# Self-attention of a Perceiver block: the value product with the values stationary and its output made transposed

**Profiler page.** How to read it: one execution, slowest core, us unless ns; L and a number is a source line. 1 busy time by engine, 2 the same in 40 slices (tenths; PEclk the granted TensorE clock), 3 DMA queues, 4 the chain that set the end, 5 groups by cost and what they waited for, 6 DMA issues and landing times. The chain is left out here.

```text
span 792.9 us, 10499 instructions
## 1 busy us (share of the span) xinstructions
PE 762.3 (96%) x3766; PEld 636.1 (80%) x3766; DVE 495.2 (62%) x717; ACT 421.1 (53%) x701; POOL 322.5 (41%) x251
## 2 busy tenths in 40 slices
PE   4999999999999999999999979999899999999988
PEld 3887888888888888777787769998778888888876
DVE  5324444464455444898875898863434798989952
ACT  4536555455545554667515466652222487788830
POOL 2475454465545743599321339947002000000002
PEclk9999999999999999999999999999999999999999
DMA  8553322332323311461211050020006699999923
GB/s 320 172 140 99 91 95 80 107 107 84 101 81 107 106 54 46 167 224 43 107 38 69 1 212 1 1 106 2 1 1 209 252 342 407 369 371 378 388 87 113
DMA packets 25762, 112.63 MB, mean 142 GB/s; under 512 B 3440, under 2 KB 4720, under 8 KB 18288
## 3 DMA queue, kind: packets, MB, share of 16 engines
q1 hardware_dynamic: 23888, 105.69, 37.9%
q0 software_dynamic: 1824, 6.29, 2.3%
HBM read 105.68 MB, written 6.29 MB: 141 GB/s over the span
## 5 line engine op out<-in xcount | busy, mean ns | idle before, releaser
L755 DVE TENSOR_TENSOR partial_max<-partial_max,banks 128x512 f32<-128x512 f32 x60 | 41.2, 686 | 147.1 <-PE banks L461 147.1
L684 POOL TENSOR_TENSOR ctxT_lo<-ctxT,ctxT_hi 128x512 fp32r<-128x512 f32 x64 | 82.7, 1293 | 89.5 <-ACT ctxT_hi L567 89.4
L1001 DVE TENSOR_TENSOR piece_lo<-piece,piece_hi 128x2048 fp32r<-128x2048 f32 x48 | 109.0, 2287 | 11.9 <-ACT piece_hi L991 11.8
L684 POOL TENSOR_TENSOR ctx_lo<-ctx,ctx_hi 128x512 fp32r<-128x512 f32 x64 | 84.4, 1318 | 74.7 <-ACT ctx_hi L571 74.5
L459 PE MATMUL banks<-g_hi,ctxT_hi 128*128 128x512 f32 x256 | 100.9, 394 | 3.5 <-DVE g_lo L838 2.5
L991 ACT ACTIVATE piece_hi<-piece 128x2048 fp32r<-128x2048 f32 x48 | 91.9, 1919 | 23.0 <-DMA piece<-in_pieces 22.9
L504 PE MATMUL banks<-probsT_hi,ctx_hi 128*128 128x512 f32 x256 | 100.8, 394 | 0.6 <-issue 0.4
L460 PE MATMUL banks<-g_hi,ctxT_lo 128*128 128x512 f32 x256 | 100.6, 393 | 0.0
L461 PE MATMUL banks<-g_lo,ctxT_hi 128*128 128x512 f32 x256 | 100.4, 392 | 0.0
L506 PE MATMUL banks<-probsT_lo,ctx_hi 128*128 128x512 f32 x256 | 99.7, 390 | 0.0
L505 PE MATMUL banks<-probsT_hi,ctx_lo 128*128 128x512 f32 x256 | 99.6, 389 | 0.0
(11 more groups left out here) (245 smaller groups left out, 1760.0 us busy)
## 6 DMA issues: line engine op xcount, KB each, us to landing
piece<-in_pieces SPq DMA_DIRECT2D x54, 1024.0 KB, 7.1
ctxT<-in_ctxT SPq DMA_DIRECT2D x32, 512.0 KB, 3.7
ctx<-in_ctx SPq DMA_DIRECT2D x32, 512.0 KB, 3.3
w_qv<-in_W_qv SPq DMA_DIRECT2D x4, 1024.0 KB, 5.6
sorted_rows<-blank SPq DMA_DIRECT2D x8, 256.0 KB, 4.5
w_q<-in_Wq SPq DMA_DIRECT2D x1, 2048.0 KB, 7.4
w_o<-in_Wo SPq DMA_DIRECT2D x1, 2048.0 KB, 8.2
sorted_tokens<-sorted_rows POOLq DMA_DIRECT2D x2, 1024.0 KB, 7.1
```

The lines of the kernel that those rows point to most:

```text
L684: return pool.tensor_tensor(out, raw, hi.bitcast(F32), ALU.subtract)
L755: dve.tensor_tensor(part, part, ps[:, score_bank(n), :], ALU.max).then_inc(maxed, 1)
L1001: eng.tensor_tensor(lo[:, :, :], raw[:, :, :], hi[:, :, :].bitcast(F32), ALU.subtract).then_inc(self.lo_made[n % self.SLOTS], 1)
```

**Starting point.**

| | before |
|---|---|
| median of 3 runs | 794.1 us |
| the profiled execution, its own time | 794.72 us |
| its span in the trace | 792.9 us |
| PE busy | 762.3 us (96%) |
| DVE busy | 495.2 us (62%) |
| ACT busy | 421.1 us (53%) |
| POOL busy | 322.5 us (41%) |

**Reference program.**

```python
q = rotary((x @ Wq + bq).reshape(b, s, NQ, D))
k = rotary((x @ Wk + bk).reshape(b, s, NKV, D))
v = (x @ Wv + bv).reshape(b, s, NKV, D)
logits = einsum('bqhgd,bkhd->bhgqk', q.reshape(b, s, NKV, g, D), k) * scale
logits = where(causal, logits, -1e30)
w = softmax(logits, axis=-1)
out = einsum('bhgqk,bkhd->bqhgd', w, v).reshape(b, s, NQ * D)
return out @ Wo + bo
```

**Change tried.** The values are the stationary operand (64 columns), the transposed probabilities move, 256 columns at a time: the same head place of two pairs of heads. The first and the second head of each pair go to the lower and the upper 64 partitions of the output, which are two column halves of the array. The output is so made transposed, with the heads' dimensions on the partitions. Its scale, the inverse sums, is spread over partitions by a product of the sums, broadcast to 64 columns, with the identity; ScalarE brings it to SBUF, and VectorE multiplies. The units of two heads are taken two at a time for this (16 groups in place of 24 units). The transposes of the outputs are gone; ScalarE's and VectorE's splits of the output read SBUF. The transposed probabilities have four buffers, not two.

```diff
+    groups = [(u,) for u in range(SINGLE)] + [(u, u + 1) for u in range(SINGLE, AU, 2)]
...
-        def value(u):
...
-            for h in range(n):
-                i, col = head_place(u, h)
-                g = (first + h) // (HEADS // KV)
-                for k in range(t + 1):
-
-                    last = pe.matmul(ps[:, value_bank(u), h * P:(h + 1) * P], m.apt[u % 2][:, i, col + k * P:col + (k + 1) * P],
-                                     m.v[:, k, g * HD:g * HD + P], start=k == 0, stop=k == t)
+        def value(g):
...
+            pe.wait_ge(inv, last_unit + 1)
+            pairs = [(u, k) for u in groups[g] for k in range(0, units[u][2], 2)]
+            for a, (u, k) in enumerate(pairs):
+                for i in range(2):
+
+                    pe.matmul(ps[i * HD:(i + 1) * HD, value_bank(g), (2 + a) * P:(3 + a) * P],
+                              m.arl[:, u % 4, k + i:k + i + 1].to_broadcast([P, HD]), ident, start=True, stop=True)
+            pe.wait_ge(pt0, last_unit + 1)
+            pe.wait_ge(pt1, last_unit + 1)
+            for k in range(t + 1):
+                for i in range(2):
+
+                    out = ps[i * HD:(i + 1) * HD, value_bank(g), 0:2 * P].rearrange("p (a q) -> p a q", a=2)
+                    last = pe.matmul(out, m.v[:, k, own * HD:(own + 1) * HD], probs_of_group(g, i, k),
+                                     start=k == 0, stop=k == t)
             last.then_inc(valued, 1)
...
-            turn(u)
-            if u == AU - 1:
-                turn_out(0)
-                turn_out(1)
-            if u >= 3:
-                value(u - 1)
-        value(AU - 1)
+            turn(u)
+            if u >= 3 and u - 1 in ends:
+                value(group_of(u - 1))
+        value(AG - 1)
         pe.wait_ge(wo_lo, QT)
-        turn_out(2)
         for t in range(NT):
             pe.wait_ge(oT_lo, t + 1)
...
-            if t == 0:
-                turn_out(3)
-            else:
+            if t:
                 ln.tensor(pe, t - 1)
...
+        def spread_out(g):
+            t, first, _ = units[groups[g][0]]
+            act.wait_ge(valued, g + 1)
+            act.activation(m.aoT[t][:, first // 2:first // 2 + 2, :],
+                           ps[:, value_bank(g), 2 * P:4 * P].rearrange("p (a q) -> p a q", a=2), ACT.Copy).then_inc(spread, 1)
...
-            act.activation(m.aoTh[t % 2][:, :, :], out_turned(t), ACT.Copy).then_inc(oT_hi, 1)
+            act.activation(m.aoTh[t][:, :, :], m.aoT[t][:, :, :], ACT.Copy).then_inc(oT_hi, 1)
...
-            dve.tensor_tensor(m.ao[t][:, first * HD:(first + n) * HD].rearrange("p (i n) -> p i n", i=n),
-                              ps[:, value_bank(u), 0:n * P].rearrange("p (i n) -> p i n", i=n)[:, :, 0:HD],
-                              m.arl[:, u % 4, 0:n].unsqueeze(2).to_broadcast([P, n, HD]), ALU.mult).then_inc(out_made, 1)
+            dve.tensor_tensor(own, own, ps[:, value_bank(g), 0:2 * P].rearrange("p (a q) -> p a q", a=2),
+                              ALU.mult).then_inc(out_made, 1)
```

More of the change, by code:

```diff
@@ L193, in __init__ @@
         self.ap = [at(f"att_probs{s}", 191 + 4 * s, [P, 2, N]) for s in range(2)]
[L194 to L197, removed]
+        self.apt = [at(f"att_probsT{s}", kb, [P, 2, 2, N]) for s, kb in enumerate((199, 32))]
+        self.aoT = [at(f"att_outT{t}", kb, [P, QT, P]) for t, kb in enumerate((146, 150, 24, 28))]
+        self.aoTh = [at(f"att_outT_hi{t}", kb, [P, QT, P], F32R) for t, kb in enumerate((199, 203, 191, 195))]
+        self.aoTl = [at(f"att_outT_lo{s}", 146 + 4 * s, [P, QT, P], F32R) for s in range(2)]
         self.piece = [weight(f"piece{s}", kb, [P, 4, 512]) for s, kb in enumerate((82, 98, 114, 130, 50, 66))]
@@ L1018, in self_attention @@
         "qk_lo_made"))
-    v_ps, v_made, v_pad = sem("v_projected"), sem("v_made"), sem("v_padded")
+    v_ps, v_made, spread = sem("v_projected"), sem("v_made"), sem("att_inv_spread")
     scored, masked, bias_made, exped, bq_scaled = (sem(x) for x in (
@@ L1023, in self_attention @@
         "att_turned", "att_pt0_made", "att_pt1_made", "att_valued", "att_inv_made", "att_out_made"))
-    o_turned, oT_hi, oT_lo, wo_done, xb, x2 = (sem(x) for x in (
-        "out_turned", "outT_hi_made", "outT_lo_made", "wo_done", "x1_biased", "x2_made"))
+    oT_hi, oT_lo, wo_done, xb, x2 = (sem(x) for x in (
+        "outT_hi_made", "outT_lo_made", "wo_done", "x1_biased", "x2_made"))
     ln.summed_from(xb, wo_done, x2)
@@ L1036, in exps_through, with group_of @@
         return sum(n for _, _, n in units[:u + 1])
+    SINGLE = HEADS // 2
+    groups = [(u,) for u in range(SINGLE)] + [(u, u + 1) for u in range(SINGLE, AU, 2)]
+    AG = len(groups)
+    def group_of(u):
+        return u if u < SINGLE else SINGLE + (u - SINGLE) // 2
     def outputs_through(t):
-        return max(u for u in range(AU) if units[u][0] == t) + 1
+        return max(g for g in range(AG) if units[groups[g][0]][0] == t) + 1
     EARLY = 3
@@ L1046, in score_bank, with value_bank, turned_probs, probs_of_group @@
         return 0 if u < EARLY else u % 2 * 2
-    def value_bank(u):
-        return 7 if u < 2 else 6 + u % 2
+    def value_bank(g):
+        return 7 if g < 2 else 6 + g % 2
+    def turned_probs(u, i, w):
+        return m.apt[u // 2 % 2][:, u % 2, i, 0:w]
+    def probs_of_group(g, i, k):
+        t, first = units[groups[g][0]][0], groups[g][0]
+        if len(groups[g]) == 2:
+            return m.apt[first // 2 % 2][:, :, i, k * P:(k + 1) * P]
+        w = (t + 1) * P
+        return turned_probs(first, i, 2 * w).rearrange("p (a w) -> p a w", w=w)[:, :, k * P:(k + 1) * P]
     def rot_bank(j):
@@ L1058, in head_place @@
         t, _, n = units[u]
-        return k // (n // 2), k % (n // 2) * (t + 1) * P
+        return k % 2, k // 2 * (t + 1) * P
+    ends = {units_of[-1] for units_of in groups}
     tiles = [("k", c) for c in range(KV * HD // P)] + [("q", c) for c in range(QT)]
     pieces = s.pieces = Pieces(m, d, sem)
-    def out_turned(t):
-        return ps[:, t % 2 * 2:t % 2 * 2 + 2, :].rearrange("p a (c n) -> p (a c) n", c=4)
     def sync_program(sp):
@@ L1154, in turn @@
             last.then_inc(turned, 1)
-        def value(u):
-            t, first, n = units[u]
-            if u == 0:
-                pe.wait_ge(v_pad, 1)
+        def value(g):
+            t, first, _ = units[groups[g][0]]
+            own, last_unit = first // (HEADS // KV), groups[g][-1]
+            if g == 0:
                 pe.wait_ge(sined, 6)
-            elif u == 2:
+            elif g == 2:
                 pe.wait_ge(sined, len(tiles))
[L1163 to L1166, removed]
-            for h in range(n):
-                i, col = head_place(u, h)
-                g = (first + h) // (HEADS // KV)
-                for k in range(t + 1):
-                    last = pe.matmul(ps[:, value_bank(u), h * P:(h + 1) * P], m.apt[u % 2][:, i, col + k * P:col + (k + 1) * P],
-                                     m.v[:, k, g * HD:g * HD + P], start=k == 0, stop=k == t)
+            if g:
+                pe.wait_ge(out_made, max(g - 1, 1))
+            pe.wait_ge(inv, last_unit + 1)
[11 more added lines that the diff above has]
+                                     start=k == 0, stop=k == t)
             last.then_inc(valued, 1)
@@ L1211, in tensor_program @@
         value(1)
-        def turn_out(t):
-            if t >= 2:
-                pe.wait_ge(oT_lo, t - 1)
-            else:
[L1217 to L1222, removed]
         for u in range(2, AU):
@@ L1227, in tensor_program @@
             turn(u)
-            if u == AU - 1:
-                turn_out(0)
-                turn_out(1)
-            if u >= 3:
-                value(u - 1)
-        value(AU - 1)
+            if u >= 3 and u - 1 in ends:
+                value(group_of(u - 1))
+        value(AG - 1)
         pe.wait_ge(wo_lo, QT)
-        turn_out(2)
         for t in range(NT):
             pe.wait_ge(oT_lo, t + 1)
-            pe.wait_ge(out_made, AU)
+            if t == 2:
+                pe.wait_ge(out_made, AG)
             for c in range(QT):
-                last = product(pe, ps[:, 4 + t, :], (m.aoTh[t % 2][:, c, :], m.aoTl[t % 2][:, c, :]),
+                last = product(pe, ps[:, 4 + t, :], (m.aoTh[t][:, c, :], m.aoTl[t % 2][:, c, :]),
                                (m.woh[:, c, :], m.wol[:, c, :]), c == 0, c == QT - 1)
             last.then_inc(wo_done, 1)
-            if t == 0:
-                turn_out(3)
-            else:
+            if t:
                 ln.tensor(pe, t - 1)
@@ L1296, in move0 @@
             act.wait_ge(turned, u + 1)
-            if u >= 2:
-                act.wait_ge(valued, u - 1)
-            act.activation(m.apt[u % 2][:, 0, 0:w], ps[:, 4, 0:w], ACT.Copy).then_inc(pt0, 1)
+            if u >= 4:
+                act.wait_ge(valued, group_of(u - 4) + 1)
+            act.activation(turned_probs(u, 0, w), ps[:, 4, 0:w], ACT.Copy).then_inc(pt0, 1)
+        def spread_out(g):
```

(54 more changed lines are left out.)

**Forecast.** TensorE was taken to set the pace from 475 to 534 us; 43.6 us removed less 28.2 added sheds 15.4, some 6 taken off leaves about 9: 794.1 - 9 = 785 us, range 777 to 799.

**Effect.** The kernel needs nearly the same time, 0.23% more.

The changed kernel takes 795.95 us (median of 12 runs, 793.63 to 797.91) against 794.38 us before (12 runs): a ratio of 1.0023, 95% interval 1.0013 to 1.0034. It is slower by 1.6 us, where 9 us less was forecast.

What follows compares the result with a forecast made beforehand.

Steps and rivals of the forecast that it cites:

- The two column halves work at the same time: Value product and spreading on TensorE: both halves overlap, 28.2 us in place of 56.5; called the open point.
- A 256-column pass alone takes 254 ns: Value product on TensorE: a 256-column pass comes to about 254 ns, between 124 and 515 ns.
- The way to a slower kernel that was named: Value product and spreading: halves run in turn, 56.5 us for 43.6, giving 803 us; chance of slower 0.23.
- TensorE sheds 15.4 us: Value product and output transposes: 43.6 us removed, 28.2 us added if the column halves overlap.
- the spreading of the inverse sums: Added on TensorE: 128 passes of 128 columns, 124 ns each before any overlap of the halves.
- The change between whole and halved array costs something: On TensorE, every group must change array mode; one of four reasons for taking off some 6 us.
- About 9 of the 15.4 us reach the end: Whole kernel: after some 6 us taken off, about 9 us remain, 794.1 to 785 us.
- The 6 us taken off: Deduction from TensorE's saving for VectorE's stretch, sixteen more ScalarE evictions, array changes and the last move of probabilities.
- Work in the stretch bound by VectorE, 465 to 475 us, counts for little: VectorE busy 9.0 of 10 us, TensorE idling; about a third of the value work lies there, gaining little.
- What follows the output product shifts with it: After the attention loop: the output product starts earlier and later stages move with it; about 9 us.

**Why the prediction was wrong.**

**The main cause.** The change took 12.5 us off the value product and the output's transposes on TensorE, of 15.4 forecast, but hardly anything ended earlier, because the value product had been what TensorE did while VectorE worked. The change computes the value product of two units of two heads in one block behind the second unit. Behind the first unit's transposes TensorE now has only scores, then waits about 1.0 us for VectorE to mask, take maxima, scale the finished group and move the transposed probabilities; behind the second it has a long block in which VectorE idles 1.9 us. From 475 to 541 us TensorE's busy time fell from 64.8 to 56.8 us and its idle time rose from 1.2 to 9.2; 6.8 us of that ended with VectorE's move. Two units with three key tiles took 5.39 us before and take 6.04 after. With the same passes, but the block cut in two so that there is value work behind every unit's transposes, the kernel took 790.6 us against 796.0 with the change and 794.4 before; with the pairing alone undone it took 792.1. The stretch from the first unit with three key tiles to the output product, at the full clock in all four traces, took 54.2 us before, 53.3 with the change, 48.0 with the block cut in two and 48.4 with the pairing undone. The two kernels that differ from the changed one in where the value work lies show the cause.

Point by point:

- *The two column halves work at the same time.* Right. A value pass of 256 columns cost 126 ns in the group's busy time, where 127 was forecast (half of 254). With the passes ordered by half and not alternately it cost 169 ns, and the kernel took 804.7 us. That 126 and 127 agree so well is luck, as the next point shows.
- *A 256-column pass alone takes 254 ns.* Too high: one half starts such a pass every 216 ns, in the changed kernel and with the passes ordered by half. The 254 was interpolated between busy times per pass, 124 ns for 128 columns and 515 for 512, which hold the end of each group of passes; by their starts the same passes are 112 and 428 ns apart, and between these a 256-column pass comes to 217. Half of 216 is 108 ns, and the rest of the 126 is again the end of each group. The way to a slower kernel that was named, halves in turn at 803 us, is not what happened: the kernel was slower with the halves overlapping.
- *TensorE sheds 15.4 us.* The passes shed 12.5 (43.6 to 31.1 us); the term that was off is the spreading of the inverse sums, 86 ns a pass in place of 62.
- *The change between whole and halved array costs something.* Right in kind. Ahead of the next scores' first weight load, behind a value product, TensorE's weight loads pause for 0.39 us, and ahead of the spreading's for 0.17; all in all 5.2 us over 14 places and 3.9 over 15. This is more than the changes cost, since earlier products still run in part of these pauses (one pause begins at 503.18 us, and the last value passes start at 503.25). The Trainium skill, "TensorEngine Tiling (Array Packing)", Key Properties, says that a change of tiling mode drains TensorE; this trace agrees with those pauses. It doesn't explain the loss: the kernel with the block cut in two has eight more such changes and is faster.
- *About 9 of the 15.4 us reach the end.* This is the step that failed. It read from the busy times (TensorE 58.7 of 59 us, VectorE 46.0) that TensorE would go on setting the pace while it shed work. VectorE's 22% of idle time was not spare: its operations stand in a chain from scores to move, in the order of its program, and TensorE's next transposes wait for the last of them. The 6 us taken off, for the stretch bound by VectorE, more evictions, the change of the array and the last move, held no wait in every pair. Only 0.9 us of the 9 arrived at the output product's start, counted from the first unit with three key tiles. With the scaling put behind the move, a single operation of 0.41 us out of that chain, a pair took 0.34 us less, and the kernel 794.4 us.
- *Work in the stretch bound by VectorE, 465 to 475 us, counts for little.* It counted against: by the first unit with three key tiles the changed kernel was 1.1 us late. TensorE's granted clock in those 10 us was 0.71 after, 0.83 before, and from 475 to 477 us 0.75 after, 1.00 before; in both kernels it fell to 0.5, the lower of its two levels (1.2 of 2.4 GHz), during a gap of 3.9 us after and 3.5 before, in which TensorE waited for exponentials. From the fourth unit's transposes to the fifth's, where the lateness arises, the changed kernel took 4.3 us against 3.1 before. The kernel with the halves in turn, whose clock was back at 1.00 from 475 us, took 3.4, so in these traces most of the 1.1 us goes with the clock. Why it stayed low for longer was not tried.
- *What follows the output product shifts with it.* It began 0.2 us later and the stage behind it took 1.0 us longer (27.33 us against 26.37), though eight transposes had left it. VectorE's split of the output used to read one operand from PSUM; now both are in SBUF, and 1.2 us became 4.5 and 4.8 when GpSimd's split of a weight piece was under way. With PSUM read again, in a kernel that leaves the low part of the output out, each split took 1.2 us and the stage 26.7 us, but the next operation was held up instead and the kernel took the same 796.0 us. So that 1.0 us is located, not proved to be this.

What stays open: how much of the 1.6 us is the clock of the early stretch and how much the longer end. The runs of the changed kernel go with the granted clock, 793.8 us at 0.996 (3 runs) and 797.5 at 0.991 (4 runs), so half a microsecond can't be put down to one place. The clock is not all of it: at 0.994 the changed kernel took 795.9 us (3 runs), and the kernel before, in the runs beside the experiments, 794.6 (18 runs).

**What to carry to other kernels.**

Work taken off a busy engine counts only as far as the ring it stands in gets shorter: lay the operations of one period out by their starting times, on all engines, and ask what the shortened engine will wait for next. When small units are joined to make longer instructions, see what the small ones had been covering; the same work cut in two and laid behind both units was worth 5.3 us here. Two engines that wait for each other in turn can set the pace though neither is busy all the time: here TensorE was busy for 56.8 and VectorE for 45.6 of 66 us.

**What the runs showed of the hardware.**

- The order of passes on two column halves matters: 126 ns a pass when lower and upper half alternate, 169 ns when all of one half come first, with 256 f32 columns and the same 160 passes. Read by their starts, the passes of one half are 216 ns apart in both orders.
- VectorE's operations on SBUF stopped for GpSimd's. A split of 1.2 us that began during GpSimd's took 4.47 and 4.79 us and in both cases ended 1.1 us after it (547.96 against 546.87, 558.66 against 557.58), as if it had waited for most of that time. The Trainium skill, "SBUF — State Buffer", section "SBUF: two separate sides", says that the two engines take a shared pair of ports exclusively, for a whole instruction, when VectorE has two SBUF inputs and GpSimd's instruction reads SBUF; these rows agree. With one operand in PSUM the split took 1.2 us, also beside GpSimd's.
